# The order of loads and stores on one SyncE queue of a grouped-convolution kernel

## The chip, the cores and the metric

The kernel runs on all 8 cores of one Trainium2 chip, each core with four of the 32 images. The metric is the device time of the slowest core in microseconds (us). Lower is better.

## What is computed

The reference, cut to what matters (`bn` is a batch norm with given mean and variance, G = 8 groups, C = 512 channels, B = 128 channels in the middle):

```
h = relu(bn1(group_conv1x1(x, w1) + b1))         # 512 -> 128 channels, 8 groups
h = channel_shuffle(h, 8)
h = bn3(bn2(depthwise3x3(h, dw_w) + dw_b))       # 9 taps for each channel
h = bn4(group_conv1x1(h, w2) + b2)               # 128 -> 512 channels, 8 groups
out = relu(x + h)                                # x: 32 x 56 x 56 x 512, float32
```

Every core reads its 25.7 MB of x once and writes as much.

## The kernel before

**Chunks.** The four images of a core are cut into 18 chunks of rows (`CHUNKS`, L52). Chunks 0, 1, 16 and 17 have 7 rows, the other fourteen have 14. A 14-row chunk is one load and one store of 1568 KB, a 7-row chunk of 784 KB. The stores of chunks 9 to 16 go out in two halves, the last one in four quarters (`store_parts`, L140). `x_sb` has 12 slots (`X_RING`, L56), chunk c uses slot c mod 12, and the output is written over the input in the slot, so that slot is free for chunk c + 12 only when the store of chunk c has landed.

**The path of a chunk.** TensorE makes the first grouped convolution from `x_sb` into PSUM (`conv1`, L462, matmul L468). ScalarE turns it into `r_sb` with bias and ReLU (`relu_r`, L322). `centre` (L332 on ScalarE for groups 0 to 6, L405 on VectorE for the others) multiplies by the middle tap and VectorE adds the eight other taps (`tap`, L417), in groups of one or two chunks. For the second convolution a chunk has four quarters of channels: ScalarE copies x plus a bias into PSUM (`seed`, L342), TensorE adds the product (`conv2`, L480), ScalarE applies ReLU and writes back into `x_sb` (`relu_x`, L348). That last step raises `out_ready`, on which the store waits.

**The order.** A table `TURNS` (L117 to L130) sets one order for TensorE and ScalarE. `LEADS` (L62) says how many chunks ahead the first convolution of a chunk stands: three for chunks 0 to 5, then four, five, and six for chunks 10 to 17. So the conv1 of chunk 15 stands ahead of all the second-convolution work of chunk 9, and both engines take their turns strictly in that order: if the load of chunk 15 has not landed, conv1(15) and `relu_r` of chunk 15 wait, and so does everything behind them.

**The DMA queue.** All DMAs are issued by SyncE (SP) in program order (L256 to L269). `load(c)` at L243 waits, for c from 12 on, until the slot's last store has landed, and then issues. `store(c)` at L251 waits for `out_ready` and issues. Before the change twelve loads go first. Then comes store 0, and after it store c and load c + 11 in turn, for c from 1 to 6, then the stores alone. Load c + 11 goes into the slot of chunk c - 1, whose store stands just ahead of store c. At the end SP waits for all stores (L269).

Of the kernel before, what the change touches and what calls it, by code (L numbers as in the profile page):

```python
# [53 lines left out]
N_CHUNKS, N_GROUPS = len(CHUNKS), len(GROUP_CHUNKS)  # L54

X_RING = 12  # L56
S_RING = 4
R_RING = 2
PAIRS = 4
SEEDS_AHEAD = 2  # L60

LEADS = [3] * 6 + [4] * 2 + [5] * 2 + [6] * 8  # L62
R_BEFORE = [0, 1]
# [76 lines left out]
def store_parts(c):  # L140

    if c == N_CHUNKS - 1:
        return [(k, k + 1) for k in range(KC)]
    return [(0, KC)] if c < N_CHUNKS // 2 else [(0, KC // 2), (KC // 2, KC)]


def build(nc, x, consts, outer, out):
    ctx = ExitStack()
    with ctx:
# [51 lines left out]
        def dram(buf, c, lo=0, hi=KC):  # L201

            whole = buf[first_pixel(c) * C:(first_pixel(c) + pixels(c)) * C].rearrange("(p f) -> p f", p=P)
            return whole[:, lo * pixels(c):hi * pixels(c)]

        def on_chip(c, lo=0, hi=KC):
            return x_sb[:, c % X_RING, lo * pixels(c):hi * pixels(c)]
# [34 lines left out]
        @block.sync  # L242
        def _(sp):  # L243
            def load(c):
                if c >= X_RING:

                    before = range(c % X_RING, c, X_RING)
                    sp.wait_ge(stored[c % X_RING], 16 * sum(len(store_parts(b)) for b in before))
                sp.dma_start(on_chip(c), dram(x, c)).then_inc(loaded[c % X_RING], 16)  # L249

            def store(c):  # L251
                for lo, hi in store_parts(c):
                    sp.wait_ge(out_ready, c * KC + hi)
                    sp.dma_start(dram(out, c, lo, hi), on_chip(c, lo, hi)).then_inc(stored[c % X_RING], 16)

            sp.dma_start(const_sb[:, :], consts).then_inc(consts_in, 16)  # L256
            load(0)
            load(1)
            load(2)
            sp.dma_start(outer_sb[:, :], outer).then_inc(outer_in, 16)  # L260
            for c in range(3, X_RING):
                load(c)
            for c in range(N_CHUNKS):
                store(c)

                if 1 <= c and c - 1 + X_RING < N_CHUNKS:
                    load(c - 1 + X_RING)
            for slot in range(X_RING):
                sp.wait_ge(stored[slot], 16 * sum(len(store_parts(c)) for c in range(slot, N_CHUNKS, X_RING)))  # L269

# [36 lines left out]
        def _(act):  # L307
# [27 lines left out]
            def seed(t, u):  # L335
                c, k = u // KC, u % KC
                if u == 0:
                    act.wait_ge(bias4_ready, 1)
                    act.wait_ge(banks_open, 2 * PAIRS)
                wait_for_pair(act, t)  # L340
                act.wait_ge(loaded[c % X_RING], 16 * (c // X_RING + 1))  # L341
                nc.scalar.activation(pair(t), by_bank(on_chip(c, k, k + 1)), ACT.Identity,  # L342
                                     bias=bias4[:, k:k + 1]).then_inc(seeded, 1)
# [6 lines left out]
            for t, (kind, n) in enumerate(TURNS):  # L350
                ahead = TURNS[t + SEEDS_AHEAD] if t + SEEDS_AHEAD < len(TURNS) else ("", 0)
                if ahead[0] == "x":
                    seed(t + SEEDS_AHEAD, ahead[1])
                if kind == "r":
# [197 lines left out]
```

## Time and profile before

| what | value |
|---|---|
| time, median of 3 runs | 167.32 us (166.78 to 167.75) |
| span of the profiled execution, slowest core | 165.2 us |
| spans of the 8 cores in it | 158.2 to 165.2 us |
| busy TensorE, VectorE, ScalarE | 129.7, 126.4, 127.2 us |
| moved by DMA on that core | 51.89 MB |
| mean rate over the span | 314 GB/s |

The span runs from the first to the last instruction of a core. The time of the profiled execution as a whole is not listed apart from its span; the median lies 2.1 us above the span, and those 2.1 us stand for what lies around it. "Busy" is the share in which an engine worked on an instruction; "DMA share" is the mean busy share of the core's 16 DMA engines. A line of SPq is a DMA that SyncE issued, at the time at which it was issued, not at the time at which it landed.

### The profile page before, as it was taken

The page shows a single profiled execution, that of the slowest core. Times are in us where ns is not written, and L with a number is a line of the kernel's source. Part 1 is how long each engine was busy: PE and PEld are TensorE (multiplying, and loading weights), DVE is VectorE, ACT ScalarE, POOL GpSimd, SP SyncE. Part 2 cuts the span into 40 slices and gives each one's busy share as a digit, 9 for nine tenths or more (in the row PEclk, how much of TensorE's full clock was granted, in tenths as well). Part 3 has the DMA queues.
Part 4 walks back from the last instruction along what each step waited for, and adds up shares of the span by engine and source line. Part 5 has one row for each costly group of instructions (what it writes and reads, how often), then busy time and mean ns, then how long its engine had stood idle before and what let it go on. Part 6 is the DMA issues. An engine that isn't in the chain of part 4 may idle for free.

```text
span 165.2 us, 1624 instructions; the slowest of 8 cores (158.2 to 165.2 us)
## 1 busy us (share of the span) xinstructions
PE 129.7 (79%) x528; PEld 54.8 (33%) x528; DVE 126.4 (77%) x136; ACT 127.2 (77%) x172; POOL 5.7 (3%) x19
## 2 busy tenths in 40 slices
PE   6171967799898895959189399599999999998910
PEld 2010422235343352525035135254344444443300
DVE  2419689999999999999999999999797199900000
ACT  3033469989999998869637739699999999999920
POOL 2200800000000000000000000000000000000000
PEclk9999999999999999999978969999999999999985
DMA  4999999999999997999999999999999999999990
GB/s 59 264 321 347 319 319 355 334 337 346 328 336 337 330 400 185 252 246 310 310 286 343 362 273 359 296 366 286 425 358 332 340 346 351 355 351 357 355 359 29
DMA packets 7063, 51.89 MB, mean 314 GB/s; under 512 B 784, under 2 KB 1424, under 8 KB 4368
## 3 DMA queue, kind: packets, MB, share of 16 engines
q1 hardware_dynamic: 7056, 51.80, 95.1%
q8 instruction: 4, 0.07, 0.2%
q14 instruction: 3, 0.02, 0.1%
HBM read 26.11 MB, written 25.69 MB: 314 GB/s over the span
## 4 chain that ended last, share of the span: by engine, by line
DMA 53%; ACT 25%; issue 8%; PE 7%; SPq 2%; ACTq 0%
DMA out<-x_sb 33%; DMA x_sb<-x 20%; ACT ps L342 17%; ACT x_sb L348 6%; PE ps L480 4%; PE ps L468 3%; ACT r_sb L322 1%; SPq L249 1%; SPq L260 1%; ACT s_sb L332 0%; SPq L256 0%; ACTq L341 0%; ACTq L321 0%
## 5 line engine op out<-in xcount | busy, mean ns | idle before, releaser
L417 DVE SCALAR_TENSOR_TENSOR s_sb<-r_sb,const_sb,s_sb 128x770 f32<-128x770 f32 (+11 forms) x112 | 118.9, 1122 | 9.2 <-ACT s_sb L332 6.2
L480 PE MATMUL ps<-s_sb,w_sb 128*128 128x392 f32 x256 | 96.7, 517 | 6.3 <-ACT ps L342 4.0
L480 PEld LDWEIGHTS ps<-s_sb,w_sb 128*128 128x128 f32 x256 | 45.5, 193 | 58.9 <-ACT ps L342 19.9
L342 ACT ACTIVATE ps<-x_sb,work_sb 128x784 f32<-128x784 f32 (+1 forms) x72 | 64.7, 898 | 0.0
L348 ACT ACTIVATE x_sb<-ps 128x784 f32<-128x784 f32 (+1 forms) x72 | 56.8, 801 | 3.0 <-PE ps L480 3.0
L468 PE MATMUL ps<-x_sb,const_sb 128*32 128x392 f32 x256 | 29.1, 573 | 20.2 <-DMA x_sb<-x 20.2
L322 ACT ACTIVATE r_sb<-ps,work_sb 128x784 f32<-128x784 f32 (+1 forms) x18 | 17.1, 949 | 25.8 <-PE ps L468 25.8
L468 PEld LDWEIGHTS ps<-x_sb,const_sb 128*32 128x32 f32 x256 | 6.9, 117 | 38.7 <-DMA x_sb<-x 25.5
L405 DVE TENSOR_SCALAR s_sb<-r_sb,const_sb,work_sb 128x784 f32<-128x784 f32 (+2 forms) x7 | 5.2, 744 | 5.6 <-PE ps L480 5.6
L332 ACT ACTIVATE s_sb<-r_sb,work_sb,const_sb 128x784 f32<-128x784 f32 (+2 forms) x7 | 8.0, 1140 | 0.2
L487 PE MATMUL ps<-zeros 1*128 1x512 bf16 x8 | 3.6, 626 | 1.3 <-POOL zeros L284 1.3
L301 POOL TENSOR_SCALAR diagonal<-outer_sb,work_sb 128x128 f32<-128x128 f32 x4 | 3.0, 763 | 9.4 <-DMA outer_sb<-outer 9.4
L378 DVE TENSOR_SCALAR sq_in<-const_sb 128x7 f32<-128x7 f32 x1 | 0.2, 170 | 2.9 <-DMA const_sb<-consts 2.9
L487 PEld LDWEIGHTS ps<-zeros 1*128 1x128 bf16 x8 | 1.0, 136 | 3.0 <-issue 1.7
L458 PEld LDWEIGHTS ps<-diagonal,outer_sb 128*128 128x128 f32 x8 | 1.4, 246 | 1.5 <-issue 1.3
L309 ACT ACT_TABLE_LOAD x1 | 1.3, 1283 | 0.7 <-PEq L538 0.7
L458 PE MATMUL ps<-diagonal,outer_sb 128*128 128x128 f32 x8 | 1.8, 354 | 0.1
L309 ACT ACTIVATE sq_out<-sq_in 128x7 f32<-128x7 f32 x1 | 0.2, 208 | 1.1 <-DVE sq_in L378 1.1
L313 ACT COPY w_sb<-ps 128x512 f32<-128x512 f32 x1 | 0.6, 573 | 0.0
L284 POOL MEMSET zeros<- 1x512 bf16 x1 | 0.5, 514 | 0.3 <-POOLq L538 0.3
L388 DVE TENSOR_SCALAR newton<-newton 128x7 f32<-128x7 f32 x2 | 0.3, 170 | 0.1
L304 POOL TENSOR_TENSOR work_sb<-work_sb,const_sb 128x4 f32<-128x4 f32 x1 | 0.4, 385 | 0.1
(24 smaller groups left out, 4.6 us busy)
## 6 DMA issues: line engine op xcount, KB each, us to landing
x_sb<-x SPq DMA_DIRECT2D x14, 1568.0 KB, 24.3
out<-x_sb SPq DMA_DIRECT2D x16, 784.0 KB, 14.3
out<-x_sb SPq DMA_DIRECT2D x7, 1568.0 KB, 16.8
x_sb<-x SPq DMA_DIRECT2D x4, 784.0 KB, 8.4
out<-x_sb SPq DMA_DIRECT2D x2, 392.0 KB, 6.2
out<-x_sb SPq DMA_DIRECT2D x4, 196.0 KB, 3.9
outer_sb<-outer SPq DMA_DIRECT2D x1, 320.0 KB, 14.3
const_sb<-consts SPq DMA_DIRECT2D x1, 85.5 KB, 2.1
```

Of the source, the lines that this page charges most:

```text
L249: sp.dma_start(on_chip(c), dram(x, c)).then_inc(loaded[c % X_RING], 16)
L301: nc.gpsimd.tensor_scalar(diagonal[:, k], ident, scale4[:, k:k + 1], None, ALU.mult)\
L322: nc.scalar.activation(by_bank(r_rows(image, lo, hi)), pair(t), ACT.Relu, bias=bias1, scale=scale1).then_inc(r_ready, 1)
L332: nc.scalar.activation(s_of_group(g), r_rows(*group_rows(g)), ACT.Identity, bias=beta, scale=tap_column(0, 0)).then_inc(centred_act, 1)
L342: nc.scalar.activation(pair(t), by_bank(on_chip(c, k, k + 1)), ACT.Identity, bias=bias4[:, k:k + 1]).then_inc(seeded, 1)
L348: nc.scalar.activation(by_bank(on_chip(c, k, k + 1)), pair(t), ACT.Relu).then_inc(out_ready, 1)
L405: nc.vector.tensor_scalar(s_of_group(g), r_rows(*group_rows(g)), tap_column(0, 0), beta, ALU.mult, ALU.add).then_inc(centred_dve, 1)
L417: nc.vector.scalar_tensor_tensor(dst, rows(r_rows(image, lo + dr, hi + dr), dc), tap_column(dr, dc), dst, ALU.mult, ALU.add).then_inc(done, 1)
L458: last = nc.tensor.matmul(ps[:, 2 * (t % PAIRS), k * P:(k + 1) * P], outer_sb[:, P + k * P:P + (k + 1) * P], diagonal[:, k], start=(k == 0 ...
L468: last = nc.tensor.matmul(bank(t, h)[2 * MID * k:2 * MID * (k + 1)], w1_sb[:, k], x_sb[:, c % X_RING, at:at + HALF], start=True, stop=True)
L480: last = nc.tensor.matmul(bank(t, h), w2_sb[:, k * P:(k + 1) * P], s_of(c, h * HALF, (h + 1) * HALF), start=False, stop=True, skip_group_c ...
L487: nc.tensor.matmul(ps[:, b], zeros[0:1, 0:P], zeros[:, :], start=True, stop=True).then_inc(banks_open, 1)
```

## The change

The number of loads that go first is 9 in place of 12. Behind them each step issues store c and then load c + 9, for c from 0 to 8; then the stores alone. Load c + 9 for c from 3 on goes into the slot of chunk c - 3. Nothing else is changed: the ring still has 12 slots, and the order of work on the other engines, the sizes and the waits of each DMA are as before.

```diff
@@ -58,6 +58,7 @@
 R_RING = 2
 PAIRS = 4
 SEEDS_AHEAD = 2
+LOADS_FIRST = 9
 
 LEADS = [3] * 6 + [4] * 2 + [5] * 2 + [6] * 8
 R_BEFORE = [0, 1]
@@ -258,13 +259,12 @@
             load(1)
             load(2)
             sp.dma_start(outer_sb[:, :], outer).then_inc(outer_in, 16)
-            for c in range(3, X_RING):
+            for c in range(3, LOADS_FIRST):
                 load(c)
             for c in range(N_CHUNKS):
                 store(c)
-
-                if 1 <= c and c - 1 + X_RING < N_CHUNKS:
-                    load(c - 1 + X_RING)
+                if c + LOADS_FIRST < N_CHUNKS:
+                    load(c + LOADS_FIRST)
             for slot in range(X_RING):
                 sp.wait_ge(stored[slot], 16 * sum(len(store_parts(c)) for c in range(slot, N_CHUNKS, X_RING)))
```

The order on SyncE before, from the remaining loads of the start to the load of chunk 15 (row 13); `x_sb<-x` is a load, `out<-x_sb` a store, 128x3136 a chunk of 14 rows and 128x1568 one of 7:

```order
5 L249 DMA x_sb<-x 128x3136 x9
6 L254 DMA out<-x_sb 128x1568 x2
7 L249 DMA x_sb<-x 128x3136
8 L254 DMA out<-x_sb 128x3136
9 L249 DMA x_sb<-x 128x3136
10 L254 DMA out<-x_sb 128x3136
11 L249 DMA x_sb<-x 128x3136
12 L254 DMA out<-x_sb 128x3136
13 L249 DMA x_sb<-x 128x3136
```

Stores 0 to 4 stand ahead of the load of chunk 15: two small and three full ones.

The same stretch of SyncE now, up to the load of chunk 15 (row 19):

```order
6 L255 DMA out<-x_sb 128x1568
7 L250 DMA x_sb<-x 128x3136
8 L255 DMA out<-x_sb 128x1568
9 L250 DMA x_sb<-x 128x3136
10 L255 DMA out<-x_sb 128x3136
11 L250 DMA x_sb<-x 128x3136
12 L255 DMA out<-x_sb 128x3136
13 L250 DMA x_sb<-x 128x3136
14 L255 DMA out<-x_sb 128x3136
15 L250 DMA x_sb<-x 128x3136
16 L255 DMA out<-x_sb 128x3136
17 L250 DMA x_sb<-x 128x3136
18 L255 DMA out<-x_sb 128x3136
19 L250 DMA x_sb<-x 128x3136
```

The loads of chunks 9 to 11 have moved from the start to behind stores 0, 1 and 2, and stores 0 to 6 stand ahead of the load of chunk 15: two small and five full ones.

## Rows read from the trace of the kernel before

**Rows 1.** The page: busy times, the DMA queue, the chain.
```profile
PE 129.7 (79%) x528; PEld 54.8 (33%) x528; DVE 126.4 (77%) x136; ACT 127.2 (77%) x172; POOL 5.7 (3%) x19
...
q1 hardware_dynamic: 7056, 51.80, 95.1%
...
DMA 53%; ACT 25%; issue 8%; PE 7%; SPq 2%; ACTq 0%
```

**Rows 2.** Span and mean granted TensorE clock of three of the cores.
```profile
core 0: 163.9 us, clock 0.967
core 1: 158.2 us, clock 0.956
...
core 7: 165.2 us, clock 0.962
```

**Rows 3.** Timeline of SyncE, core 7: start, duration, line, DMA, count.
```profile
28.90 6.48 SPq L254 DMA_DIRECT2D out<-x_sb  x2
62.27 0.34 SPq L249 DMA_DIRECT2D x_sb<-x  x1
...
78.55 0.34 SPq L249 DMA_DIRECT2D x_sb<-x  x1
...
110.83 0.34 SPq L249 DMA_DIRECT2D x_sb<-x  x1
```

**Rows 4.** Timeline of SyncE, core 0.
```profile
63.70 0.34 SPq L249 DMA_DIRECT2D x_sb<-x  x1
...
77.83 0.34 SPq L249 DMA_DIRECT2D x_sb<-x  x1
...
110.76 0.34 SPq L249 DMA_DIRECT2D x_sb<-x  x1
```

**Rows 5.** Stretches of core 7: busy us by engine, PEclk, DMA share, GB/s.
```profile
44.00:60.00 16.00, 14.36 (x76) 6.35 (x77) 15.96 (x12) 16.00 (x20) 0.00 (x0) 1.00 0.99 342
60.00:70.00 10.00, 8.10 (x37) 3.94 (x35) 9.86 (x7) 8.50 (x12) 0.00 (x0) 1.00 0.84 248
70.00:80.00 10.00, 7.42 (x34) 3.37 (x32) 10.00 (x7) 8.46 (x11) 0.00 (x0) 1.00 1.03 284
```

**Rows 6.** Stretches of core 0, same columns (PE, PEld, DVE, ACT, POOL).
```profile
44.00:60.00 16.00, 14.66 (x77) 6.62 (x78) 15.96 (x12) 16.00 (x20) 0.00 (x0) 1.00 0.99 343
60.00:70.00 10.00, 8.07 (x36) 3.75 (x34) 9.86 (x7) 8.49 (x12) 0.00 (x0) 1.00 0.61 191
...
80.00:90.00 10.00, 9.06 (x40) 4.38 (x38) 9.86 (x7) 9.05 (x13) 0.00 (x0) 1.00 1.05 320
90.00:100.00 10.00, 6.44 (x27) 3.03 (x27) 9.86 (x8) 5.57 (x8) 0.00 (x0) 0.83 0.97 330
100.00:110.00 10.00, 6.99 (x29) 2.91 (x28) 9.86 (x10) 5.53 (x8) 0.00 (x0) 0.83 0.97 305
...
120.00:140.00 20.00, 19.83 (x59) 8.58 (x58) 14.70 (x19) 20.00 (x27) 0.00 (x0) 1.00 1.01 344
```

**Rows 7.** Timeline of TensorE, core 7: conv1 of chunks 15 and 17.
```profile
105.02 1.52 PE L468 MATMUL ps<-x_sb,const_sb 128*32 128x392 f32 x16 [1.74 <-DMA x_sb<-x]
...
118.44 0.87 PE L468 MATMUL ps<-x_sb,const_sb 128*32 128x392 f32 x8
```

**Rows 8.** Timeline of TensorE, core 0: conv1 of chunks 15 and 17.
```profile
105.47 2.84 PE L468 MATMUL ps<-x_sb,const_sb 128*32 128x392 f32 x16 [3.01 <-DMA x_sb<-x]
...
120.44 0.87 PE L468 MATMUL ps<-x_sb,const_sb 128*32 128x392 f32 x8
```

**Rows 9.** DMA issues of the page: count, KB each, median us to landing.
```profile
out<-x_sb SPq DMA_DIRECT2D x7, 1568.0 KB, 16.8
```

**Rows 10.** Waits of SyncE, core 7: us in total, times, longest.
```profile
SPq L249 <- DMA out<-x_sb: 70.1, 6, 26.9
...
SPq L269 <- DMA out<-x_sb: 6.0, 1, 6.0
```

**Rows 11.** Waits of SyncE, core 0: the last wait.
```profile
SPq L269 <- DMA out<-x_sb: 2.7, 1, 2.7
```

## The prediction

> **What bounds the kernel now.** I read the page first. The three compute engines are each busy for 77 to 79% of the span, while the one DMA queue takes 95.1% of the 16 DMA engines' time, and the chain that ended last is 53% DMA and 25% ScalarE [rows 1]. So no compute engine is the bound by its sum; two things take turns, and the stretches show where.
>
> SyncE's timeline shows the phases. Stores 0 and 1 are issued from 28.90 us on, but the next load, that of chunk 12, only at 62.27 us [rows 3]. It needs the slot of chunk 0, so 62.27 us is when store 0 had landed: 33 us after its issue, since the twelve loads issued earlier were moved first. In all SyncE stands 70.1 us in such waits of loads for stores [rows 10], which is what the change is aimed at. The question is what these waits cost. The queue's own work tells it: from 44 to 60 us core 7 moves 342 GB/s at a share of 0.99, from 60 to 70 us 248 at 0.84, from 70 to 80 us 284 [rows 5]. On core 0 it is 343, then 191 at a share of 0.61 [rows 6]. That is the gap: at about 60 us the twelve loads are through, only stores 0 and 1 are left in the queue, and SyncE still waits. After 80 us the DMA share is 0.97 or more, although SyncE goes on waiting ahead of each load; those later waits starve nothing. So of 70 us of waiting only one gap is real.
>
> The second thing is the end. Conv1 of chunk 15 starts at 105.02 us on core 7 and had waited 1.74 us for its load, and at 105.47 us on core 0, after 3.01 us [rows 7, 8]. From 120 to 140 us ScalarE is busy for 20.00 of 20 us [rows 6]. By the order of turns all the second-convolution work of chunks 9 to 17 comes behind chunk 15, so from there on ScalarE works without a gap to the end. Whatever moves the landing of load 15 moves the end, unless the end is held by stores: SyncE's last wait is 6.0 us on core 7 and 2.7 us on core 0 [rows 10, 11]. On core 0 nothing to speak of is queued behind the last store, and its end is ScalarE's. The cores end apart, core 1 at 158.2 us, core 0 at 163.9, core 7 at 165.2 [rows 2]; I work with cores 0 and 7.
>
> **The change, part by part.** No DMA is added or dropped, and no engine but SyncE has another order. Four effects, for core 0.
>
> First, two more full stores stand ahead of load 15: seven stores in place of five. A full one is 1568 KB [rows 9], or 1.606 MB, together 3.21 MB. After the gap core 0 moves 320, 330 and 305 GB/s with loads and stores mixed [rows 6], mean 318. 3.21 MB / 318 GB/s = **10.1 us later**. Load 15 can't land early for being issued early, because what stands ahead of it on the queue is moved first, as store 0 shows (above).
>
> Second, the gap goes. Core 0 missed (343 - 191) x 10 us = 1.52 MB, or **4.4 us at 343 GB/s**. Core 7 missed (342 - 248) x 10 + (342 - 284) x 10, which is 1.52 MB and 4.4 us as well [rows 5]. I take it whole. Would the queue run dry in a new place? When load c + 6 lands, chunk c can be finished, and until its store is issued the queue still holds two stores and two loads, 6.4 MB or 20 us at 318 GB/s. The work of a chunk is far shorter: ScalarE's 127.2 us over 18 chunks is 7 us each [rows 1]. And a load from chunk 12 on now waits for a store issued three chunks earlier, against a median landing of 16.8 us [rows 9] and three chunks of 3.21 MB, 10 us each. That wait costs nothing, by this cover; if it fails, the gap comes back.
>
> Third, mixed traffic begins earlier, since three loads less are at the start: 4.82 MB, 14 us. If these 14 us run at 318 in place of 343 GB/s, that is 14 x (1 - 318/343) = **1.0 us**. Below, nothing (the whole difference may be the other core's traffic); above, see the second rival.
>
> Fourth, from load 15 to load 17 there are 4.82 MB of queue (store 7, load 16, store 8, load 17), 15.1 us at 318. Before, conv1(17) came 14.97 us after conv1(15) [rows 8]: **0.2 us**. On core 7 it was 13.42 us [rows 7], so there 1.7 us.
>
> Conv1 of chunks 9 to 14 will come later too, by the same kind of shift, but all of that ends in the wait for load 15 and is not added. VectorE is busy for 9.86 of 10 us up to 110 us [rows 6], with its taps ahead of the second convolution; it gets its inputs later, and the second convolution that needs it is later by more or less the same. I cost it at nothing; if it lost its lead, a part of a chunk's taps would show as a TensorE wait of 1 to 3 us in the tail.
>
> Sum for core 0: 10.1 - 4.4 + 1.0 + 0.2 = **+6.9 us**, passed on whole by ScalarE's gapless tail: 163.9 + 6.9 = 170.8 us. Core 7: 10.1 - 4.4 + 1.0 + 1.7 = +8.4 us for ScalarE's end, but its last wait of 6.0 us had queued stores in it. In the tail the loads are then done, and a full chunk without a load is 1.606 MB in the time of four seeds and four ReLUs, which the queue at 344 GB/s moves in 4.7 us; so the queue empties and the wait falls to 2.7 us as on core 0. 165.2 + 8.4 - 3.3 = 170.3 us. The slowest core is then at 170.8, which is 5.6 us above 165.2. The median of the runs is 167.3, 2.1 above that span: **172.9 us**.
>
> The last wait has other bounds. The row of core 0 says 2.7 us. By the Trainium skill (DMA: Bandwidth & Descriptors, "Anatomy of one DMA") a DMA costs some 2.0 us beside its bytes; with 2.0 in place of 2.7 the ends would come 0.7 us earlier, an estimate from that page. No run here shows a DMA alone.
>
> **Rivals.** (1) Faster: the bytes set the end. The queue is busy for 95.1% of the span [rows 1] and each core must move 51.8 MB; if the tail of stores and not ScalarE holds the end, filling the gap gives all of its 4.4 us, 167.3 - 4.4 = 162.9 us. It speaks for this that core 7's last wait is 6.0 us and that the DMA share in the tail is 1.01. Against it: ScalarE's tail is gapless at the same time, so both would have to come earlier, and ScalarE cannot unless load 15 lands earlier, with 3.21 MB more ahead of it. It decides from the point at which load 15 lands before 105 us. Chance 0.10. The Trainium skill (DMA: Bandwidth & Descriptors, "Bandwidth") puts HBM at about 358 GB/s for each core with both cores of a pair streaming; a kernel bound by bytes alone would by that page need an estimated 145 us, and any idle queue time saved would be a gain. That is this rival's rule. The trace reaches 342 to 344 GB/s in unmixed stretches, so it agrees on the rate; but rate is not what the order changes.
>
> (2) Slower by more: mixed traffic costs more than 318 GB/s says. On core 0 load 12 was issued at 63.70 us, load 14 at 77.83 and load 17 at 110.76 [rows 4], and these are the landings of stores 0, 2 and 5. Between the last two 9.63 MB landed in 32.93 us, 292 GB/s, since a landing goes by the slowest of the 16 DMA engines. At 292 the stores cost 11.0 us and the earlier mixing 14 x (1 - 292/343) = 2.1 us: 11.0 + 2.1 + 1.5 (4.82 MB in 16.5 us against 14.97) - 4.4 = +10.2, or 174.1 on core 0 and 8.9 more than now, 176.2 us in all. If the gap gives nothing back, since it had let the slow DMA engines catch up, it would be 180.6. Chance 0.22.
>
> (3) Little or no change: the slower rate after the gap was itself due to a short queue. Then a deeper one brings 343 GB/s back after 80 us too. On core 0 the stores cost 9.4 us, the gap gives 4.4, the 25 us from 80 to 105 us give 25 x (1 - 318/343) = 1.8, and the earlier mixing and the fourth term cost nothing: +3.2, or 167.1 us. Core 7 has 9.4 - 4.4 - 1.8 + 0.6 (14.0 us against 13.42) - 3.3 = +0.5, or 165.7. The slowest is then 1.9 above 165.2, 169.2 us in all; and to be within 0.5% one more microsecond must come from the slow DMA engines lagging less. For it: the stretch just behind the gap is slow too, 284 GB/s on core 7 [rows 5]. Against: the share there was 1.03, and 0.97 and more later, so nothing stood idle. Chance 0.13, of which 0.07 falls within 0.5%.
>
> (4) That the change doesn't do what it says: the wait could stay if landings took longer than three chunks. Covered above; it would fall into (2).
>
> **How the numbers follow.** The forecast has chance 0.55, from 170.5 to 175; its ends are the third term at nothing with a shorter last wait, and half of the way to rival 2's first value and a little over. With 0.10 for (1), 0.22 for (2) with (4) in it, and 0.13 for (3), the range goes from 167.5 us, which leaves out (1) and part of (3), to 178, which leaves out the upper part of (2). A measurement of this kernel can tell about 0.5% from no change, 0.8 us. Faster by over that: 0.10. Within it: 0.07. Slower: 0.83.
>
> **What would show it.** In the changed kernel's profile: no slice near 60 to 70 us with a DMA share under 0.9; SyncE's waits of loads for stores gone; conv1 of chunk 15 on the slow cores at 111 to 114 us, behind a wait for its load; conv1(11) and conv1(12) some 8 to 10 us later than before; ScalarE without a gap behind chunk 17; the DMA share under 0.9 in the last 30 us, since the stores then wait for ScalarE; a last wait of 2 to 3.5 us on every core. The prediction is wrong if load 15 lands before 108 us on the slow cores, or if it lands late and the tail is shorter than now. From conv1(15) to the start of the last wait that tail is 165.2 - 6.0 - 105.0 = 54.2 us on core 7 and 163.9 - 2.7 - 105.5 = 55.7 us on core 0.

## The result, and the profile after

The changed kernel takes **176.03 us** (median of 4 runs, 173.67 to 177.18) against 167.05 us before (median of 4). The ratio is 1.049, 95% interval 1.039 to 1.059: the change makes the kernel slower by 4 to 6%. The ratio goes by the runs in the fast state alone and leaves out that of 177.18 us, in which the cores of one die took over 1% longer than those of the other. The forecast was 172.9 us, in a range of 167.5 to 178.

The profiled execution has a span of 171.9 us, 6.7 more than the one before [rows 1, 2], and a time of 173.67 us. It is the quickest of the four; in two of the others, of 175.88 and 176.18 us, the slowest core took 174.1 and 174.4 us. So the two traces show 6.7 of the 8 to 9 us, and the steps below are read against these 6.7.

Lines of the page after: busy times, the queue, the chain, and the half-size stores (count, KB each, median us from issue to landing).

```profile
PE 135.0 (79%) x528; PEld 56.8 (33%) x528; DVE 126.4 (74%) x136; ACT 128.1 (75%) x172; POOL 5.8 (3%) x19
...
q1 hardware_dynamic: 7056, 51.80, 87.3%
...
DMA 39%; ACT 31%; PE 13%; issue 12%; SPq 2%; ACTq 0%
...
out<-x_sb SPq DMA_DIRECT2D x16, 784.0 KB, 3.5
```

The queue's share falls from 95.1% to 87.3%, and stores have left the chain: what is left of DMA in it, 39%, are loads. The half-size stores now land 3.5 us after their issue in the median; before it was 14.3. Hardly anything is queued ahead of them.

The waits of SyncE after, core 7 (us in total, times, longest):

```profile
SPq L255 <- ACT x_sb L348: 144.1, 28, 20.6
SPq L269 <- DMA out<-x_sb: 1.5, 1, 1.5
```

The row of loads that wait for stores, 70.1 us before [rows 10], is gone. The change does what it says. The 144.1 us in its place are waits of stores for ScalarE's output.

TensorE after, core 7: conv1 of chunks 11, 12, 15 and 17.

```profile
73.99 2.00 PE L468 MATMUL ps<-x_sb,const_sb 128*32 128x392 f32 x16 [2.85 <-DMA x_sb<-x]
87.00 2.84 PE L468 MATMUL ps<-x_sb,const_sb 128*32 128x392 f32 x16 [4.38 <-DMA x_sb<-x]
...
116.09 1.52 PE L468 MATMUL ps<-x_sb,const_sb 128*32 128x392 f32 x16 [0.97 <-DMA x_sb<-x]
...
129.51 0.87 PE L468 MATMUL ps<-x_sb,const_sb 128*32 128x392 f32 x8
```

Conv1(15) starts 11.1 us later than before (105.02, [rows 7]), and from it to conv1(17) it is 13.42 us, the same as before. What comes behind conv1(17) has a fixed length: to the start of SyncE's last wait it is 40.5 to 40.9 us on all eight cores of the changed kernel and 39.8 to 40.8 us before (40.7 to 40.9 on cores 0 and 7 both times). So the end of a core is the start of conv1(17), some 40.8 us and the last wait.

Stretches of core 0 after: the old place of the gap, and the tail.

```profile
60.00:70.00 10.00, 5.94 (x22) 2.45 (x23) 9.86 (x7) 2.22 (x3) 0.00 (x0) 0.66 1.03 318
...
120.00:140.00 20.00, 19.94 (x67) 8.98 (x66) 12.04 (x13) 20.00 (x27) 0.00 (x0) 1.00 0.76 296
```

The gap is filled: 318 GB/s at a share of 1.03 where there were 191 at 0.61 [rows 6]. Yet ScalarE is busy for 2.22 of those 10 us in place of 8.49, because its loads are late although the queue works. In the tail ScalarE is busy throughout, and the DMA engines for 0.76 of the time from 120 to 140 us and 0.63 from 140 to 155. Most of the idle DMA time has moved from 60 us to the end, where nobody can use it.

A smaller gap is new. Core 7 after:

```profile
96.00:98.00 2.00, 0.38 (x2) 0.00 (x0) 2.00 (x2) 2.00 (x3) 0.00 (x0) 1.00 0.51 207
```

SyncE stands ahead of store 6 here until chunk 6 is done, issues it at 97.51 us and load 15 at 97.89 us. Before, load 15 was issued at 90.13 us. Chunk 6 is late because conv1(12), which stands ahead of its last work, waited for load 12 until 87.00 us. So what is queued is not all that makes load 15 late here; the late load 12 also delays the moment at which load 15 is issued.

**What the mean rate hides.** A load counts as landed when all 16 DMA engines have done their part. Here is what core 7 had moved when a load landed. Before, up to the landings of load 12 and of load 15:

```profile
DMA packets 2504, 21.99 MB, mean 305 GB/s; under 512 B 272, under 2 KB 400, under 8 KB 1040
...
DMA packets 3418, 32.21 MB, mean 307 GB/s; under 512 B 369, under 2 KB 497, under 8 KB 1142
```

After, the same two:

```profile
DMA packets 2968, 27.18 MB, mean 312 GB/s; under 512 B 322, under 2 KB 450, under 8 KB 1090
...
DMA packets 3854, 36.35 MB, mean 313 GB/s; under 512 B 425, under 2 KB 553, under 8 KB 1299
```

The queue up to and with load 12 holds 21.29 MB before and 24.50 MB after, up to load 15 it holds 30.93 and 34.14 MB (counted from the order, with 0.42 MB of constants). What was moved beyond that belongs to later DMAs, done by the engines that are ahead: 0.7 and 1.3 MB before, 2.7 and 2.2 MB after. The quick engines run ahead and the load waits for the slowest.

The trace also has the 16 semaphore increments of each DMA. From them, for core 7, the us between the first and the last increment of a load (and the time of the last one, for loads 12 and 15):

```
kernel           load 9    load 12        load 13   load 14   load 15
before            3.1       2.2 (72.2)      2.2       4.5       5.2 (105.0)
changed           4.1      11.8 (87.0)     13.3      13.6       8.2 (116.0)
order9_wait       3.0       6.4 (81.5)      8.2       8.2       6.5 (112.1)
order9_late       3.9       8.9 (86.3)      9.1       5.1       1.9 (103.5)
order9_nostore    3.1       2.3 (65.8)      1.0       0.8       0.9 (86.8)
lf12              2.7       1.4 (70.6)      0.9       1.4       1.3 (105.8)
lf11              3.6       4.5 (72.6)      7.7       7.1       8.7 (103.3)
lf10              3.0      10.4 (79.5)     12.8      15.6      13.5 (112.6)
lf8               4.3       2.1 (88.5)      2.8       1.9       2.7 (120.3)
pool_stores       5.5       5.2 (83.9)      5.8       4.6       5.9 (114.3)
```

I call this spread the drift. For loads 3 to 8, ahead of which only loads stand in all of these kernels but lf8 and pool_stores, it is 1.4 to 3.5 us on core 7, even with a deep queue, and up to 13.6 us in the changed kernel. The other cores show the same: over all eight, load 12 has 1.2 to 2.2 us before and 7.8 to 11.8 us in the change, load 14 2.2 to 4.6 us and 9.7 to 13.7 us.

### The profile page after: what moved, and what is told of

Its sections match the earlier page's. It is cut to its first block, busy times and chain, and to the rows that moved or that the text cites. A ratio compares the mean times of both kernels' runs of the same rounds, so it can differ in the third digit from the quotient of the medians.

```text
span 171.9 us, 1624 instructions; the slowest of 8 cores (166.7 to 171.9 us)
## 1 busy us (share of the span) xinstructions
PE 135.0 (79%) x528; PEld 56.8 (33%) x528; DVE 126.4 (74%) x136; ACT 128.1 (75%) x172; POOL 5.8 (3%) x19
## 3 DMA queue, kind: packets, MB, share of 16 engines
q1 hardware_dynamic: 7056, 51.80, 87.3%
## 4 chain that ended last, share of the span: by engine, by line
DMA 39%; ACT 31%; PE 13%; issue 12%; SPq 2%; ACTq 0%
DMA x_sb<-x 39%; ACT ps L342 18%; ACT x_sb L348 9%; PE ps L480 8%; PE ps L468 5%; ACT r_sb L322 3%; SPq L261 1%; SPq L250 1%; ACT s_sb L332 0%; SPq L255 0%; SPq L257 0%; ACTq L341 0%; ACTq L321 0%
## 5 line engine op out<-in xcount | busy, mean ns | idle before, releaser
L480 PE MATMUL ps<-s_sb,w_sb 128*128 128x392 f32 x256 | 99.0, 527 | 3.6 <-ACT ps L342 3.2
L480 PEld LDWEIGHTS ps<-s_sb,w_sb 128*128 128x128 f32 x256 | 46.8, 198 | 58.5 <-ACT ps L342 19.4
L468 PE MATMUL ps<-x_sb,const_sb 128*32 128x392 f32 x256 | 31.7, 617 | 28.8 <-DMA x_sb<-x 28.8
L468 PEld LDWEIGHTS ps<-x_sb,const_sb 128*32 128x32 f32 x256 | 7.3, 122 | 48.4 <-DMA x_sb<-x 33.3
## 6 DMA issues: line engine op xcount, KB each, us to landing
x_sb<-x SPq DMA_DIRECT2D x4, 784.0 KB, 10.1
```

Source lines behind the costliest of these rows:

```text
L468: last = nc.tensor.matmul(bank(t, h)[2 * MID * k:2 * MID * (k + 1)], w1_sb[:, k], x_sb[:, c % X_RING, at:at + HALF], start=True, stop=True)
L480: last = nc.tensor.matmul(bank(t, h), w2_sb[:, k * P:(k + 1) * P], s_of(c, h * HALF, (h + 1) * HALF), start=False, stop=True, skip_group_c ...
```

## The experiments

Two theories stood at the start. A, the order and the drift: load 15 is late because two more stores stand ahead of it, and because the mixed queue never runs short, so the slow DMA engines never catch up. B: only one of the two counts, or the mean rate alone. Ratios are to the kernel before on the same chip. It took 166.6 us beside order9_wait, lf11, lf10 and order9_lead4, 168.5 us beside order9_late, order9_nostore, pool_stores and act_stores, and 168.3 us beside lf12, lf11_lead5 and lf8; runs of different groups are compared by ratio.

**order9_wait.** The order of the change, with the waits brought back:

```diff
                 if c + LOADS_FIRST < N_CHUNKS:
+                    if c >= 1:
+                        sp.wait_ge(stored[c - 1], 16 * len(store_parts(c - 1)))
                     load(c + LOADS_FIRST)
```

> The changed kernel's order of DMAs, word for word, but each load c + 9 (from c = 1) also waits until store c - 1 has landed, so the queue is kept short as before the change. Theory A (drift): the 16 DMA engines drift apart because the mixed queue is never short; a short queue lets the slow ones catch up. Then the 16 increments of load 12 come within 2 to 4 us of each other in place of 12, conv1(15) starts at 110 to 112 us on the slow core in place of 116, and the time is 170 to 173 us. Rival B (bytes alone, drift belongs to mixed traffic at any depth): the spread stays near 10 us, conv1(15) at 116 us or later since waits are added, time 175 to 179 us.

Measured: 172.48 us, ratio 1.033 (1.029 to 1.037), against 1.049 for the change. The time lies in theory A's range of 170 to 173 us. The waits that the change set out to remove are back, 59.6 us of them on core 7, and the kernel is quicker for it:

```profile
SPq L250 <- DMA out<-x_sb: 59.6, 8, 13.9
```

The drift halves, to 6.4 to 8.2 us, not to 2 to 4, and conv1(15) starts at 112.1 us on core 7. So about a third of the loss, 1.6 of 4.9%, goes with the missing waits, and two thirds are left with the order as it is. The queue does not stand idle for it: from 60 to 110 us the DMA share is 0.97 to 0.99 on every core.

**order9_late.** Stores 5 and 6 behind load 15, everything else as in the change:

```diff
-                store(c)
+                if c in (5, 6):
+                    sp.wait_ge(out_ready, (c + 1) * KC)
+                else:
+                    store(c)
                 if c + LOADS_FIRST < N_CHUNKS:
                     load(c + LOADS_FIRST)
+                if c == 6:
+                    store(5)
+                    store(6)
```

> The changed kernel, but stores 5 and 6 go out behind load 15 in place of ahead of it and of load 14; loads 14 and 15 are issued at the same moments as in the change (chunks 5 and 6 done), and load 15 has five stores ahead of it, as before the change. If the stores ahead in the queue are what delays load 15 (the prediction's first term, two stores of 4.8 to 5 us each), conv1(15) on the slow cores falls from 116 to 106 to 109 us and the time to 166 to 170 us. If the order in the queue matters little and the DMA engines' drift from mixing does it, conv1(15) stays at 112 us or later and the time at 172 us or more.

Measured: 176.13 us, ratio 1.048 (1.040 to 1.056), no gain at all over 1.049, which speaks against A. The trace says otherwise. Core 7, conv1 of chunks 15 and 16 (L474 is L468 of the other kernels):

```profile
109.02 1.52 PE L474 MATMUL ps<-x_sb,const_sb 128*32 128x392 f32 x16
...
122.31 1.54 PE L474 MATMUL ps<-x_sb,const_sb 128*32 128x392 f32 x8 [6.22 <-DMA x_sb<-x]
```

Load 15 lands at 103.5 us, 12.5 us earlier than in the change, and conv1(15) does not wait. It was issued at 94.5 us in place of 97.9, so its way through the queue took 9.0 us in place of 18.1; at most 3.4 of the 12.5 us are the earlier issue. But load 16 now stands behind stores 5, 6 and 7 and lands at 122.3 us; TensorE waits 6.22 us for it, and the end is held from there. So the count of stores ahead of a load does set its landing, by about the 9.6 to 10.1 us of their bytes and some drift more, and a store that is put off is only handed on to the next load. The half of the expectation on load 15 held, the half on the time (166 to 170 us) did not: I had looked at one load, and they stand in a row.

**order9_nostore.** Stores 0 to 8, and with them that part of the output, left out. The loads' waits for their slots (L243), and those for the stores that are gone at the end, are left out with them; the main part of the edit:

```diff
-                store(c)
+                if c < LOADS_FIRST:
+                    sp.wait_ge(out_ready, (c + 1) * KC)
+                else:
+                    store(c)
```

> The changed kernel with stores 0 to 8 left out; every load is issued when it is in the change (nine first, then one as each chunk is done). For the drift of the DMA engines alone. If drift needs writes mixed with reads, the 16 increments of loads 9 to 15 come within 4 us of each other. If it grows with the depth of the queue or with time, they lie 8 us and more apart for the later loads whenever the queue is not empty. The time itself says little: 155 to 162 us, since ScalarE's and VectorE's work is then nearly all.

Measured (a single run): 152.5 us, less than the 155 to 162 expected. The drift is 2.3 us at load 12 and about 1 us for the later ones. While load 12 lands the queue is deep, from load 13 on it is short, so only loads 9 to 12 are evidence: 2.3 to 3.1 us on core 7 and at most 4.2 us on any core, where the change has up to 11.8 us. Core 7 had moved 19.88 MB when load 12 landed, 0.2 MB over the 19.68 MB of its queue. In these runs a large drift shows only where reads and writes are mixed.

**lf11, lf10, lf8, lf12.** The dose: one number, `LOADS_FIRST`, changed.

```diff
-LOADS_FIRST = 9
+LOADS_FIRST = 11
```

> LOADS_FIRST = 11: load 11 behind store 0, everything else of the order and of the waits as before the change; loads 12 to 17 still wait for the store sent just ahead, and load 15 has the same five stores ahead of it. Only the gap at 60 to 70 us can change, since load 11 is still in the queue when load 12 can be issued. If the gap costs its missed bytes (4.4 us, the prediction's second term), load 15 lands some 4 us earlier and the time is 163 to 165 us. If the gap only let the slow DMA engines catch up (theory A), it gives nothing: 166 to 169 us.

> LOADS_FIRST = 10: load c + 10 behind store c, one full store less ahead of load 15 than in the changed kernel, loads from 12 on wait for the store two before. If the time follows the count of stores ahead of load 15 alone, it lies half way, 4.8 us of landing less than the change: 170 to 172 us. If the drift needs the missing waits, it is nearer to the change, 173 to 175 us.

> LOADS_FIRST = 12: load c + 12 directly behind store c, so each load waits for the store just issued and the queue runs empty every time; four stores ahead of load 15 in place of five. Theory (count of stores, drift, gaps together): the spread of the 16 increments stays at 1 to 3 us, but each wait for the landing leaves a gap of 2 us or more in the queue; conv1(15) comes at 100 to 110 us and the time is 165 to 172 us. If the drift were the only thing that counts, this would be the fastest of all, under 164 us.

> LOADS_FIRST = 8: one load less at the start than in the change, eight stores ahead of load 15. By the count of stores and the drift the step from 9 to 8 costs 3 to 6 us as the one from 10 to 9 did: 178 to 182 us. If the cost came from the missing waits alone (none is left at 9), 8 gives the same as 9: 175 to 177 us.

Measured:

```
loads first   stores ahead of load 15   load c waits for store   time us   ratio (95% interval)
12            4                         just sent                182.76    1.086 (1.082 to 1.090)
12 (before)   5                         one before               167.05    1
11            5                         one before               164.15    0.986 (0.982 to 0.990)
10            6                         two before               172.03    1.027 (1.023 to 1.032)
9 (change)    7                         three before             176.03    1.049 (1.039 to 1.059)
8             8                         four before              187.27    1.111 (1.105 to 1.116)
```

Both ends are bad, for opposite reasons. With 12 each load waits for the store just issued, the drift is gone (0.9 to 1.4 us from load 12 on, core 7), and the queue stands dry: a share of 0.53 from 60 to 70 us, 0.62 from 70 to 80 and 0.69 from 80 to 90. Core 2 of it:

```profile
60.00:70.00 10.00, 7.92 (x31) 3.64 (x30) 9.96 (x7) 7.50 (x11) 0.00 (x0) 0.83 0.53 132
```

I had expected 165 to 172 us; conv1(15) comes at 105.8 us on core 7, in the range expected, but the gaps cost far more. With 8, load c + 8 is issued when chunk c is done and conv1(c + 8) stands ahead of the second convolution of chunk c + 2, so only one chunk of that work lies between issue and need (two in the change). TensorE waits 38.9 us for loads in all on the slowest core (28.8 in the change), and the time misses the expectation of 178 to 182 by 5 us. The drift there is 1 to 3 us from load 12 on: the queue again runs short (0.71 from 70 to 80 us, 0.73 from 100 to 110 us on core 4), this time since the loads are issued too late.

With 10 the time, 172.03 us, lies where the count of stores had put it (170 to 172 us), although the drift is as large as with 9.

With 11 the time is best. Nothing but the place of load 11 differs from the kernel before, and load 12 is issued at 58.28 us in place of 62.27 on core 7. Core 7 of lf11, the old place of the gap:

```profile
60.00:70.00 10.00, 7.70 (x31) 3.38 (x30) 9.86 (x7) 6.51 (x9) 0.00 (x0) 0.83 0.96 307
70.00:80.00 10.00, 9.89 (x42) 4.74 (x40) 10.00 (x7) 9.74 (x13) 0.00 (x0) 1.00 1.02 324
```

307 and 324 GB/s in place of 248 and 284 [rows 5] are (59 + 40) x 10 us = 1.0 MB, or 3 us. The time is in the range expected (163 to 165 us), but not by the way expected. Load 15 lands only 1.7 us earlier (103.3 against 105.0) and not some 4, and the drift there grows from 5.2 to 8.7 us; conv1(17) even comes 1.2 us later (119.60 against 118.44; why, see the last section). The whole gain of core 7 is at the end: its last wait is 1.5 us in place of 6.0, and 1.2 - 4.5 = -3.3 us is the difference of the spans, 161.9 against 165.2. So on this core the filled gap let the last stores land earlier, and not ScalarE's tail begin earlier.

**order9_lead4.** The change with a shorter lead of conv1:

```diff
-LEADS = [3] * 6 + [4] * 2 + [5] * 2 + [6] * 8
+LEADS = [3] * 6 + [4] * 12
```

> The changed kernel with conv1 only four chunks ahead from chunk 8 on in place of five or six; its DMA order is untouched. If the late load of chunk 15 costs time only because nine chunks of second-convolution work stand behind it in the fixed order, two chunks of it now go ahead, 12 us of ScalarE's tail are done while it waits, and the time falls to 166 to 171 us (VectorE's taps may take a part back). If the loads or the stores themselves set the end, it stays at 174 to 177 us.

Measured: 173.22 us, ratio 1.040 (1.038 to 1.042). Its interval overlaps that of the change (1.039 to 1.059), so a gain is not shown, where 166 to 171 us, 3 to 6%, were expected. What took it is VectorE. Core 4's TensorE waits:

```profile
PE ps L480 <- DVE s_sb L417: 19.3, 3, 6.8
PE ps L468 <- DMA x_sb<-x: 8.5, 4, 3.8
```

The wait for loads shrinks to 8.5 us, and 19.3 us of waiting for VectorE's taps take its place. The lead of six is what hides VectorE; that the fixed order hands the late load on is borne out only as far as that goes.

**lf11_lead5.** `LOADS_FIRST = 11` with leads of five from chunk 10 on:

```diff
-LEADS = [3] * 6 + [4] * 2 + [5] * 2 + [6] * 8
+LEADS = [3] * 6 + [4] * 2 + [5] * 10
```

> LOADS_FIRST = 11 with conv1 five in place of six chunks ahead from chunk 10 on. One chunk of second-convolution work moves ahead of each wait for a load. If ScalarE's fixed order behind load 15 still sets the end, 1 to 5 us less than with 11 alone (159 to 163 us). If VectorE, which was starved at a lead of four, is already short of input at five, the same or more: 164 to 168 us.

Measured: 165.24 us, ratio 0.983 (0.979 to 0.987), which lf11's interval overlaps: no gain that can be told. The last wait of its slowest core says why:

```profile
SPq L269 <- DMA out<-x_sb: 10.0, 1, 10.0
```

From conv1(17) to the last wait it is now 34.5 us in place of 40.8: ScalarE is done earlier, and SyncE then waits 8.4 to 11.8 us for stores on the eight cores. The time falls into the second range of the expectation, but the reason is not VectorE, for which TensorE waits 3.8 us. Here the bytes set the end (the queue is busy for 95.8% of the span), which was the prediction's first rival.

**pool_stores, act_stores.** Twelve loads first, then loads 12 to 17 on SyncE's queue, and all stores from another engine. The edit of pool_stores against the kernel before, cut; in act_stores ScalarE issues each store one turn after its data is ready:

```diff
             for c in range(3, X_RING):
                 load(c)
-            for c in range(N_CHUNKS):
-                store(c)
-
-                if 1 <= c and c - 1 + X_RING < N_CHUNKS:
-                    load(c - 1 + X_RING)
+            for c in range(X_RING, N_CHUNKS):
+                load(c)
...
+            def store(c):
+                for lo, hi in store_parts(c):
+                    pool.wait_ge(out_ready, c * KC + hi)
+                    pool.dma_start(dram(out, c, lo, hi), on_chip(c, lo, hi)).then_inc(stored[c % X_RING], 16)
```

> Twelve loads first as before the change, but every store is issued by GpSimd on its own queue, so stores 0 and 1 need not pass behind the twelve loads, and no load stands behind a store. If one shared queue with stores ahead of loads is the cost, load 12 is issued soon after 40 us, load 15 lands before 100 us, and the time is 158 to 164 us. If two queues only mix reads and writes earlier and let the DMA engines drift, loads 3 to 11 land later than now, and the time is 167 us or more.

> As pool_stores, but the stores are issued by ScalarE on its own hardware queue, each one turn after its data is ready. The same two cases for the loads; ScalarE pays for 29 issues with a wait each, some 0.1 to 0.4 us apiece, 3 to 10 us of which up to half lies in its gapless tail. 159 to 168 us if separate queues help, 169 us or more if they don't.

Measured: 175.57 us (ratio 1.043, 1.034 to 1.052) and 180.95 us (1.076, 1.065 to 1.087). Of pool_stores:

```profile
x_sb<-x SPq DMA_DIRECT2D x14, 1568.0 KB, 39.8
```

A full load lands 39.8 us after its issue in the median (24.3 before), and load 9 at 61.3 us in place of 51.4. Load 12 is issued at 42.6 us on core 7, as the first case had it, but load 15 lands at 114.3 us and not before 100. Stores 0 and 1 no longer pass behind the loads; they and the next ones pass between them. The Trainium skill (DMA: Bandwidth & Descriptors, "Issuing engines are not separate DMA queues") says that DMAs of different issuing engines run on the same 16 DMA engines and interleave. By that rule a second queue brings no bandwidth, and these two runs agree: the mean rates over the span are 298 and 291 GB/s, against 314 before.

## Why the prediction was right, and where a step failed

The direction and the path held: loads stand behind more stores, conv1(15) waits, ScalarE's tail passes the wait on whole. The median lies 3.1 us above the forecast, inside the range. The sum was made for core 0, and there the span rose by 7.6 us where +6.9 was forecast. That it is so near is partly luck: the first three terms, 6.7 us in the forecast, were 10.1 us, and two errors the other way made up for most of it. By its steps:

- *Two more stores ahead of load 15, 10.1 us.* Held. order9_late takes them away and load 15 lands 12.5 us earlier, 2.4 more than the term, with less drift in it (1.9 us against 8.2) and an issue 3.4 us earlier.
- *The gap gives back 4.4 us, taken whole, and nothing is set down for the drift.* **This step failed.** The gap is filled, but conv1(15) came 11.1 us later on core 7 and 10.1 us on core 0, against the 6.7 us that the first three terms make. The sum took a landing for the mean rate. Worked out on core 7: two stores of 3.21 MB at the old mean of 307 GB/s are 10.5 us. The lead of the quick engines grew from 1.3 to 2.2 MB at load 15, 0.9 MB or 3.0 us. The mean rate rose from 307 to 313 GB/s; 36.35 MB at 307 would take 118.4 us and took 116.0, which gives 2.4 us back. 10.5 + 3.0 - 2.4 = 11.1 us. So filling the gap and mixing earlier, -4.4 + 1.0 = -3.4 in the forecast, were together worth -2.4, and 3.0 us of drift were missing. Rival 2 had the sentence, that the gap lets the slow engines catch up, at a chance of 0.22. lf11 fills the same gap without another store ahead, and there too load 15 came only 1.7 us earlier, with more drift.
- *The queue does not run dry in a new place, by a cover of 20 us.* Not quite: on core 7 its share was 0.51 from 96 to 98 us. When load 12 landed, 2.7 of the 6.4 MB counted as cover had been moved by the quick engines. The 3.7 MB left last some 12 us, an estimate at 313 GB/s, and from that landing to the issue of store 6 it was 10.5 us (87.00 to 97.51) and not 7.
- *Mixed traffic earlier, 1.0 us.* Not measured apart; it is in the 2.4 us above.
- *Loads 15 to 17, 0.2 us on core 0 and 1.7 us on core 7.* On core 7 nothing: 13.42 us before and after. On core 0 it was 13.41 us in place of 14.97, so 1.6 us less and not 0.2 more. Conv1(17) does not wait on either.
- *A load's wait for a store three before costs nothing.* Held: the row is gone.
- *VectorE costs nothing.* Held in the change: it idles 7.5 us for `r_sb` from 83.6 us on, but no single wait for it on TensorE's side is over 0.7 us. order9_lead4 shows how near it was.
- *The last wait, 2.7 us, and 2 to 3.5 us on every core.* It was 1.5 to 1.8 us on every core, 0.9 us less than forecast on core 0. The Trainium skill (DMA: Bandwidth & Descriptors, "Anatomy of one DMA") has its 2.0 us beside the bytes for a DMA that GpSimd issues; on SyncE's queue here a 196 KB store landed 2.0 us after its issue in the median, its bytes included. The forecast took 3.3 us off for core 7, and 4.5 came off: 11.1 - 4.5 = 6.6, the difference of the two spans to 0.1 us. On core 0 it is 10.1 - 1.6 - 0.9 = 7.6 us, the difference of its spans.
- *What would show it.* Conv1(15) was to start at 111 to 114 us and conv1(11) and (12) 8 to 10 us later. They came at 116.1 us, and 12.5 and 14.8 us later (73.99 and 87.00 against 61.47 and 72.23): outside. The bytes of the stores ahead of these loads are 10.5 us at 307 GB/s, and most of the rest is the drift, which grows up to load 14. The other signs were as said: SyncE's waits gone, no short queue at 60 to 70 us, ScalarE without a gap in the tail, and a DMA share under 0.9 there.

Rival 1, the bytes set the end, is wrong for this change and right for lf11_lead5, where ScalarE is taken off the end.

What stays open is what makes the 16 DMA engines drift when reads and writes are mixed. The Trainium skill (DMA: Bandwidth & Descriptors, "Why a DMA increments its semaphore by 16 and not by 1") says that the engines of a DMA finish independently and that only the full 16 means that all has landed; the spreads agree. Which engines lag, and whether it is the neighbour core's traffic, these runs don't tell. Nor is it shown that a queue that is short is by itself what closes the drift: lf12 and lf8, with a queue that runs dry at times, have little of it, and order9_wait, in which it hardly does, has about half, and that is all. That drift goes with lost time shows even within the one run before the change: cores 0, 2, 4 and 7 have 5.2 to 6.8 us at load 15 and end at 163.9 to 165.2 us, the other four 2.4 to 4.0 us and end at 158.2 to 159.8 us. Which of the two brings the other is not shown.

## What to carry to other kernels

A long wait ahead of an issue costs only what the queue stands idle for; of 70 us of waiting here some 3 to 4 us were real, and moving one load (lf11) was enough to fill them. Issuing loads later so that they need not wait is no gain if more stores then stand ahead of them. Whatever is put ahead of a load on the same queue delays that load by its bytes, and putting it off hands the delay to the next load. Judge a load by its landing, not by the mean rate of the queue: where loads and stores mix in a queue that is never short, the slowest DMA engine came up to 13.6 us behind the first in the change, and up to 15.6 us in lf10.

## What was not expected of the hardware

**The drift** above: 1 to 4 us with loads alone, up to 13.6 us in the change and 15.6 us in lf10, where loads and stores alternate and the queue is hardly ever short, and 1 to 3 us mixed where it runs dry.

**A wait for a load can cost twice.** lf11, core 7, TensorE around conv1(15):

```profile
103.32 2.84 PE L468 MATMUL ps<-x_sb,const_sb 128*32 128x392 f32 x16 [3.21 <-DMA x_sb<-x]
...
113.11 0.87 PE L468 MATMUL ps<-x_sb,const_sb 128*32 128x392 f32 x8
```

The stretch behind it (PE, PEld, DVE, ACT, POOL, granted clock, DMA share, GB/s):

```profile
104.00:108.00 4.00, 4.00 (x19) 1.55 (x12) 4.00 (x4) 1.71 (x2) 0.00 (x0) 0.50 0.99 365
```

The granted clock is 0.50, which is 1.2 GHz, behind 3.21 us without a matmul; from 98 to 100 us TensorE had been busy throughout, at a clock of 1.00. Conv1 takes 2.84 us in place of 1.52, and from conv1(15) to conv1(16) it is 9.8 us where it is 6.9 in the kernel before, after a wait of 1.74 us at full clock (105.02 to 111.95). That is why lf11's load 15 is 1.7 us earlier and its conv1(17), at 119.60 us, 1.2 us later. It is also in the change: its conv1(12) waited 4.38 us and took 2.84. It is not so every time: in order9_wait, core 7, conv1(15) waited 3.05 us and took 1.52.
